# First attention as one straight program with GpSimd summing every denominator, and a softmax over heads that sums three planes

**Trace summary.** The page is one execution under the profiler, slowest core; times in us unless marked ns, Lnnn a source line. Parts: engine busy times, 40 slices in busy tenths (PEclk is TensorE's granted clock), DMA queues, the critical chain, the costliest instruction groups (busy, mean ns, idle before and its releaser), DMA issues. The chain is left out here.

```text
span 3068.9 us, 34891 instructions
## 1 busy us (share of the span) xinstructions
PE 2572.8 (84%) x12325; PEld 998.0 (33%) x12325; DVE 2206.5 (72%) x1855; ACT 1674.6 (55%) x2130; POOL 826.1 (27%) x433
## 2 busy tenths in 40 slices
PE   6989898989898998848069998999999899988697
PEld 3444443434343443423012222222222222224353
DVE  4756665656665663463159999999999999985766
ACT  2443443434343443213069988999998999962101
POOL 1343434434353432002012222222222222221111
PEclk7999999989999998867579999999999999997797
DMA  1000000000000001000510010000011000000000
GB/s 53 6 1 5 1 5 1 5 1 5 6 0 6 0 2 75 1 0 5 159 42 25 26 29 25 25 25 25 25 30 26 25 25 25 25 13 13 1 0 14
DMA packets 73989, 59.84 MB, mean 19 GB/s; under 512 B 56864, under 2 KB 60704, under 8 KB 73120
## 3 DMA queue, kind: packets, MB, share of 16 engines
q1 hardware_dynamic: 73024, 55.33, 6.1%
q10 hardware_dynamic: 864, 3.15, 0.6%
HBM read 49.94 MB, written 11.53 MB: 20 GB/s over the span
## 5 line engine op out<-in xcount | busy, mean ns | idle before, releaser
L875 POOL TENSOR_TENSOR hs_exps<-hs_exps,hs_r_total 128x2048 f32<-128x2048 f32 x64 | 291.7, 4557 | 1006.4 <-ACT hs_r_total L1020 1006.4
L546 ACT ACTIVATE aa_probs<-aa_slot 128x1024 f32<-128x1024 f32 (+1 forms) x320 | 283.5, 893 | 508.7 <-PE aa_slot L455 255.5
L1002 ACT ACTIVATE hs_rounded<-hs_slot 128x1024 bf16<-128x1024 f32 x512 | 487.6, 1067 | 21.4 <-PE hs_slot L928 21.4
L1010 ACT ACTIVATE hs_exps<-hs_slot 128x1024 f32<-128x1024 f32 x512 | 476.4, 1051 | 14.4 <-PE hs_slot L928 13.8
L928 PE MATMUL hs_slot<-l1a_q_stack,hs_k_tile 48*128 48x512 bf16 x2048 | 354.7, 388 | 137.4 <-DMA hs_k_tile<-k_scratch 88.5
L1075 DVE TENSOR_TENSOR hs_exps<-hs_exps,hs_total 128x2048 f32<-128x2048 f32 x192 | 427.7, 2283 | 33.4 <-ACT hs_total L1017 33.4
L664 DVE TENSOR_REDUCE aa_part_max<-aa_slot 128x2 f32<-128x1024 f32 (+3 forms) x288 | 298.5, 1084 | 78.5 <-PE aa_slot L432 77.5
L920 PE MATMUL hs_slot<-hs_maxima,net_w_neg_ident_bf 128*128 128x512 bf16 x1024 | 287.8, 384 | 67.2 <-DVE hs_maxima L1058 67.2
L453 PE MATMUL aa_slot<-aa_q_hi,aa_k_stack 128*128 128x512 f32 (+3 forms) x640 | 287.9, 450 | 38.3 <-DVE aa_part_max L664 25.0
L469 PE MATMUL aa_acc_y<-aa_probs,aa_values 128*64 128x512 f32 (+3 forms) x1280 | 311.2, 568 | 0.0
L579 POOL TENSOR_TENSOR aa_den_even<-aa_den_even,aa_probs 128x1024 f32<-128x1024 f32 (+1 forms) x104 | 223.4, 2148 | 275.3 <-ACT aa_probs L546 267.2
(11 more groups left out here) (208 smaller groups left out, 3092.7 us busy)
## 6 DMA issues: line engine op xcount, KB each, us to landing
hs_v_padded<-v_scratch SPq DMA_DIRECT2D x64, 256.0 KB, 2.9
hs_k_tile<-k_scratch SPq DMA_DIRECT2D x128, 96.0 KB, 3.1
l_w_ff_tw<-in_ff_tw SPq DMA_DIRECT2D x2, 2048.0 KB, 10.1
v_scratch<-ph_values_padded SPq DMA_DIRECT2D x1, 4096.0 KB, 20.7
part_scratch<-ph_parts SPq DMA_DIRECT2D x6, 512.0 KB, 4.0
k_scratch<-part_scratch SPq DMA_DIRECT2D x12, 256.0 KB
l1a_q_stack<-part_scratch ACTq DMA_DIRECT2D x12, 256.0 KB
aa_weights<-in_aa_pairs SPq DMA_DIRECT2D x8, 320.0 KB, 2.8
```

The costliest lines, as they stand in the source:

```text
L546: nc.scalar.activation(probs_of(sec, c, kt)[:, :, a:], sl[:, :, a:], ACT.Exp, scale=1.0 / 8.0).then_inc(act_read, 1)
L875: nc.gpsimd.tensor_tensor(e, e, rtot[:, None, :].broadcast_to([P, 4, CW]), ALU.mult).then_inc(pool_scaled, 1)
L1002: nc.scalar.activation(rounded[:, g % 2, places(j)], slot[:, no % SLOTS], ACT.Copy).then_inc(read, 1)
L1010: nc.scalar.activation(ex[:, g % 2, places(j)], slot[:, no % SLOTS], ACT.Exp, scale=scale).then_inc(read, 1)
```

**Old kernel.**

| what | us |
|---|---|
| time, median of 3 (lowest to highest) | 3045.55 (3036.89 to 3054.94) |
| the profiled execution: its own time / its span | 3070.78 / 3068.9 |
| TensorE, VectorE, ScalarE, GpSimd busy over the span | 2572.8, 2206.5, 1674.6, 826.1 |
| first attention, about | 73 to 1200 in the span |
| softmax over heads, about | 1585 to 2760 in the span |

**Computes.**

```python
# first attention
att = einsum('bhqd,bhkd->bhqk', rope(q), rope(k)) * 64 ** -0.5
att = softmax(where(causal_mask, att, -inf), axis=-1)
y = einsum('bhqk,bhkd->bhqd', att, v)           # then y @ W_out.T + b_out
# softmax over heads
scores = einsum('bqnd,bknd->bnqk', q, k) / sqrt(8)
attn = softmax(scores, axis=1)                  # axis of the 16 heads
out = einsum('bnqk,bknd->bqnd', attn, v)
```

**Change tried.** In the first attention the loop becomes one straight list of steps for all pairs, on every engine, with all waits on constants. The steps are taken by twos: two score blocks, then the two value blocks of two steps ago. GpSimd adds all key blocks of a chunk into one sum; VectorE's adds and the second operand of the ones product are gone. There are seven probability tiles for five. The denominator of a chunk is taken 4 steps after its last score, the output projection 6 steps after. In the softmax over heads VectorE's last fold adds three planes (0 to 2 with 4 to 6), and TensorE sums planes 3 and 7 by themselves, ahead of that fold, and the three folded ones behind it.

```diff
-PROBS = 5
+PROBS = 7
+DEN_LAG = LAG + 2
+OUT_LAG = LAG + 4
...
+    steps = [(p, c, kt) for p in range(PAIRS) for c in range(NC) for kt in range(4 * c + 4)]
...
+    for first in range(0, len(steps) + OUT_LAG, 2):
+        both = (first, first + 1)
+        plan += [("score", "act") + steps[i] for i in both if i < len(steps)]
+        plan += [("value", None) + steps[i - LAG] for i in both if LAG <= i < len(steps) + LAG]
+        for i in both:
+            if chunk_end(i - DEN_LAG):
+                plan.append(("den", "act") + steps[i - DEN_LAG][:2])
+            if chunk_end(i - OUT_LAG):
+                plan.append(("out", "dve") + steps[i - OUT_LAG][:2])
+            if i < len(steps):
+                plan += ahead.get(steps[i], [])
...
-        section_of(lead)
-        with eng.Fori(0, PAIRS - 1) as i:
-            section_of(body.within(i))
-        section_of(tail)
...
-                    if sec is not lead:
-                        pe.wait_ge(dve_read, sec.before("dve_read"))
-                        pe.wait_ge(act_read, sec.before("act_read"))
...
-                                nc.tensor.matmul(o, const["ones"][:, 0:KD], acc_p[:, c % 2, h], start=True, stop=False)
-                                last = nc.tensor.matmul(o, const["ones"][:, 0:KD], acc_d[:, c % 2, h],
-                                                        start=False, stop=True)
+                            last = nc.tensor.matmul(sl[KD * h:KD * h + KD, 0], const["ones"][:, 0:KD], den[:, c % 2, h],
+                                                    start=True, stop=True)
...
+                    if INCREMENTS["added"](step):
...
+                        elif c and kt == 1:
+                            nc.gpsimd.tensor_tensor(dst, probs_of((p, c, 0)), src, ALU.add).then_inc(added, 1)
+                        else:
+                            nc.gpsimd.tensor_tensor(dst, dst, src, ALU.add).then_inc(added, 1)
...
-                            nc.vector.tensor_tensor(dst, dst, src, ALU.add).then_inc(dve_added, 1)
...
+                def sum_first(g):
+                    pe.wait_ge(added, ADDS * g + 2)
...
+                    for i in (3, 7):
+                        nc.tensor.matmul(total[:], const["ident"][:], part[:, i], start=(i == 3), stop=False)
+                def sum_rest(g):
+                    pe.wait_ge(added, ADDS * g + 3)
+                    for i in range(3):
+                        last = nc.tensor.matmul(total[:], const["ident"][:], part[:, i], start=False, stop=(i == 2))
...
+                        if j == 1 and g + 1 < GROUPS:
+                            sum_first(g + 1)
                     if g + 1 < GROUPS:
-                        sum_up(g + 1)
+                        sum_rest(g + 1)
...
-                    nc.vector.tensor_tensor(part[:, 0:4], part[:, 0:4], part[:, 4:8], ALU.add).then_inc(added, 1)
+                    nc.vector.tensor_tensor(part[:, 0:3], part[:, 0:3], part[:, 4:7], ALU.add).then_inc(added, 1)
```

More of the change, by code:

```diff
@@ L147, with prepare, maxima, turn @@
 SLOTS = 3
-PROBS = 5
+PROBS = 7
 LAG = 2
+DEN_LAG = LAG + 2
+OUT_LAG = LAG + 4
 PAIR_COLS = 6 * P
-def pair_schedule(following):
+def prepare(p, c):
+    return [("rope", "dve", p, 1, c), ("rope", "dve", p, 0, c), ("v", "dve", p, c), ("hi", None, p, 1, c),
+            ("hi", None, p, 0, c), ("lo", None, p, 1, c), ("lo", None, p, 0, c)]
+def maxima(p, c):
+    return [("max", "dve", p, qt, g) for qt in range(4 * c, 4 * c + 4) for g in range(c + 1)]
+def turn(p, c):
+    return ("turn", "act", p, c)
@@ L164, in pair_schedule, with last_maximum, attention_schedule, place @@
+def last_maximum(p, c):
+    return maxima(p, c)[-1]
+def attention_schedule():
     ahead = {}
-    def place(c, kts, items):
+    def place(p, c, kts, items):
         for k, item in enumerate(items):
[L168 to L203, removed]
-    return plan
[L207 to L213, removed]
@@ L216 @@
[L216 to L228, removed]
-INCREMENTS = {
[L233 to L246, removed]
-}
@@ L250 @@
[L250 to L270, removed]
@@ L273, in attention_a @@
-def attention_a(nc, const, x, n, w_pairs, bias_pairs, value_bias, out_bias, trig):
[L280 to L289, removed]
-        section_of(lead)
-        with eng.Fori(0, PAIRS - 1) as i:
-            section_of(body.within(i))
-        section_of(tail)
+            ahead.setdefault((p, c, kts[k * len(kts) // len(items)]), []).append(item)
@@ new lines, in attention_schedule @@
+    for p in range(PAIRS):
+        place(p, 0, range(0, 4), prepare(p, 2))
+        if p:
+            place(p, 0, [1], [turn(p, 1)])
+        place(p, 1, range(0, 5), maxima(p, 2))
+        place(p, 1, range(4, 8), prepare(p, 3))
+        place(p, 1, [6], [turn(p, 2)])
+        place(p, 2, range(0, 8), maxima(p, 3))
+        place(p, 2, [10], [turn(p, 3)])
+        if p + 1 < PAIRS:
+            place(p, 3, range(4, 8), prepare(p + 1, 0))
+            place(p, 3, range(8, 10), maxima(p + 1, 0))
+            place(p, 3, range(9, 11), prepare(p + 1, 1))
+            place(p, 3, [11], [turn(p + 1, 0)])
+            place(p, 3, range(12, 16), maxima(p + 1, 1))
@@ new lines, in attention_schedule @@
+    steps = [(p, c, kt) for p in range(PAIRS) for c in range(NC) for kt in range(4 * c + 4)]
+    plan = prepare(0, 0) + prepare(0, 1) + maxima(0, 0) + [turn(0, 0)] + maxima(0, 1) + [turn(0, 1)]
+    chunk_end = lambda i: i >= 0 and i < len(steps) and steps[i][2] == 4 * steps[i][1] + 3
+    for first in range(0, len(steps) + OUT_LAG, 2):
[9 more added lines that the diff above has]
+                plan += ahead.get(steps[i], [])
@@ new lines, in attention_schedule, with added_with @@
+    return plan
+def added_with(step):
+    p, c, kt = step
+    return (p, c, 1) if c and kt == 0 else step
+INCREMENTS = {
+    "filled": lambda s: 1 if s[1] else 0,
+    "dve_read": lambda s: 1 if s[1] == "dve" else 0,
+    "act_read": lambda s: 1 if s[1] == "act" else 0,
+    "rotated": lambda s: 1 if s[0] == "rope" else 0,
+    "hi_done": lambda s: 4 if s[0] == "hi" else 0,
+    "lo_done": lambda s: 2 if s[0] == "lo" else 0,
+    "max_done": lambda s: 1 if s[0] == "max" and s == last_maximum(s[2], s[3] // 4) else 0,
+    "row_loaded": lambda s: 32 if s[0] == "turn" else 0,
+    "value_done": lambda s: 1 if s[0] == "value" else 0,
+    "added": lambda s: 1 if s[0] == "value" and added_with(s[2:]) == s[2:] else 0,
+    "y_done": lambda s: 1 if s[0] == "den" else 0,
+}
@@ new lines, with __init__, after @@
+class Counts:
+    def __init__(self, plan):
+        self.at = {step: i for i, step in enumerate(plan)}
+        self.sums = {}
+        for sem, inc in INCREMENTS.items():
+            total = 0
+            self.sums[sem] = []
+            for step in plan:
+                total += inc(step)
+                self.sums[sem].append(total)
+    def after(self, sem, step):
+        return self.sums[sem][self.at[step]]
+def attention_a(nc, const, x, n, w_pairs, bias_pairs, value_bias, out_bias, trig):
+    plan = attention_schedule()
+    fills = [s for s in plan if s[1]]
+    fill_no = {s: i for i, s in enumerate(fills)}
+    scores = [s for s in plan if s[0] == "score"]
+    score_no = {s[2:]: i for i, s in enumerate(scores)}
+    after = Counts(plan).after
@@ L296, in first, with chunk_before @@
     def first(c, kt):
         return max(0, kt - 4 * c) * P
+    def chunk_before(p, c, back):
+        i = NC * p + c - back
+        return (i // NC, i % NC) if i >= 0 else None
     with ExitStack() as stack:
@@ L345, in attention_a, with slot_of, probs_of @@
         prepared = s.sem("ones_and_zeros_prepared")
[L346 removed]
         x_biased = s.sem("x_biased")
         hi_rows = {0: slice(0, KD), 1: slice(KD, P)}
[L351 to L355, removed]
+        def slot_of(step):
+            return slot[:, fill_no[step] % SLOTS]
+        def probs_of(step):
+            return probs[:, score_no[step] % PROBS]
         with nc.Block(no_gpsimd_drain=True) as block:
@@ L370, in _ @@
                 load_out(0)
[L372 to L390, removed]
+                for step in plan:
+                    kind, p = step[0], step[2]
+                    if kind == "turn":
+                        c = step[3]
+                        sp.wait_ge(act_read, after("act_read", step))
+                        if chunk_before(p, c, 1):
+                            sp.wait_ge(row_loaded, after("row_loaded", step) - 32)
+                        for h in range(2):
+                            dst = q_lo[h][KD:KD + 1, chunk(c)].rearrange("o (j q) -> o j q", j=4)
+                            sp.dma_start(dst.bitcast(F32), rows[4 * h:4 * h + 4, c % 2, :].bitcast(F32))\
+                                .then_inc(row_loaded, 16)
+                    elif kind == "v" and step[3] == NC - 1 and p + 1 < PAIRS:
+                        sp.wait_ge(dve_read, after("dve_read", step))
+                        sp.wait_ge(loaded, 48 * (p + 1))
+                        load(p + 1)
```

(7 more changed lines are left out.)

470 lines of the change are left out of this document (215 added, 255 removed).

**Estimate beforehand.** TensorE was taken to limit the first attention and VectorE the softmax over heads; 3045.6 less 108 (attention) and 47 (softmax) gave 2890 us, with 2815 to 2965 us 8 times in 10.

**Effect.** Slower: a run takes 0.87% more time than it did.

| | before | after |
|---|---|---|
| median, us (lowest to highest), 6 runs each | 3046.48 (3036.89 to 3059.47) | 3073.01 (3068.26 to 3080.92) |
| after / before (95% interval) | | 1.0087 (1.0058 to 1.0116) |
| profiled execution: own time / span, us | 3070.78 / 3068.9 | 3073.71 / 3071.9 |
| TensorE, VectorE, ScalarE, GpSimd busy, us | 2572.8, 2206.5, 1674.6, 826.1 | 2614.4, 1997.5, 1671.2, 1107.3 |
| first attention, first to last normalized product, us | 96.5 to 1195.5 (1099.0) | 96.3 to 1226.6 (1130.3) |

The kernel became slower by 0.87%. The attention lost 31 us, the softmax over heads gained 4; the unrelated work between the two varies from profile to profile (388 us before, 370 after), so a verdict comes from the ratios and a place from the stages. From here on a kernel is compared with the kernel before timed beside it.

What follows compares the result with a forecast made beforehand.

Steps and rivals of the forecast that it cites:

- a slower end: Whole kernel: GpSimd falls behind in every long chunk, 155 us a pair, 3111 us; chance of slower 0.04.
- Steps by twos halve the changes between scores and values: First attention: fewer 0.81 us stands of the load after each value block, 4 us gained over 20 pairs of steps.
- Half of TensorE's other slot waits go: First attention: of TensorE's other 7 us idle a pair, half goes as VectorE loses its adds, 3.5 us gained.
- The loop's turn: First attention: without the loop's barrier the next pair's blocks fill the idle weight loads, 6.6 us a pair gained.
- The second operand of the ones product: First attention: its passes on TensorE go, 3.4 us gained over four chunks of a pair.
- GpSimd slows the chain: First attention, last chunk: GpSimd's adds and subtractions take about as long as TensorE's work, 4 us a pair lost.
- the rival: First attention: GpSimd falls behind, TensorE waits for denominators and tiles and loses its clock; 3111 us, slower 0.04.
- the 108 us forecast for it: First attention: the whole forecast gain, 13.5 us a pair by 8 pairs.
- The softmax over heads, 47 us: Softmax over heads: whole gain, 37 us from the shorter fold and 10 from an earlier total.
- the fold's part: Softmax over heads: folding three planes of four saves a quarter of 2.292 us by 64 groups, 37 us on VectorE.
- The extra plane costs TensorE, which has room: Softmax over heads: the extra plane's work falls on TensorE, with no time charged for it.
- the 10 us forecast for a total that comes earlier: Softmax over heads: an earlier total closes some of VectorE's 60 us idle, 10 us gained.

**Why the prediction was wrong.**

The prediction was 2890 us, 155 us below the kernel before, with a slower end at 4 in 100. The kernel took 3073.01 us, 0.87% more. **The main cause is the order that taking steps by twos gives the maxima.** Two scores and two values now stand in one piece, and behind them up to four maxima in a row, on three PSUM slots. VectorE stands 2.7 to 3.0 us under the scores and values; then TensorE stands while VectorE takes its 1.2 us reductions one after the other. TensorE's weight loads waited 73 us for reductions in 800 us of the attention, 52 before, and the chunk that holds sixteen maxima went from 34.5 us, with TensorE at its higher level of 2.4 GHz throughout, to 46.1 us at a mean clock of 0.82. With one thing moved, the first step's blocks for later chunks (half of the maxima, and with them some projections and rows) from behind the values to between the scores and the values, the kernel took 2962.65 us instead of 3073.01. That is 110 us, or 14 us a pair, 103 of them in the attention's own length. Of these 103 us TensorE stands for 47; for the other 56 the same number of matmuls takes longer, at a mean clock of 0.91 against 0.95.

Step by step:

- **Steps by twos halve the changes between scores and values, 4 us a pair gained: this step failed.** It priced the twos by what they save TensorE and didn't ask what stands between the pieces. With steps taken by ones the kernel took 2962.66 us, by twos with the maxima spread 2962.65 us (0.9727 and 0.9698 of the kernel before), so the twos save nothing that was measured; as the change has them they cost 14 us a pair.
- **Half of TensorE's other slot waits go, 3.5 us a pair, since VectorE loses its adds: wrong in sign.** VectorE did become free, 483.6 to 354.4 us busy in 800 us of the attention, but TensorE's waits for its reductions rose from 52 to 73 us there. A slot comes free when the reduction that reads it is over, and with three slots and four reductions in a row that is soon the previous reduction in line, however idle VectorE was before. The prediction counted the load of the engine waited for, where it had to look at the order of its queue.
- **The loop's turn, 6.6 us a pair: right, and the clock gave more.** The unrolled program with nothing else changed took 2977.56 us, 75 us below the kernel before beside it; seven turns of 6.6 us are 46 us. In the two traces TensorE's standing time in the attention fell by 42 us, 96 to 54. The other 28 of the 69 us by which the attention became shorter are the same 4396 matmuls in 975 us for 1003, at a mean clock of 0.98 for 0.95.
- **The second operand of the ones product, 3.4 us a pair: it fits, but wasn't measured alone.** With the maxima spread and the rows of maxima sent one step earlier, putting it and VectorE's odd adds back cost 29 us; eight times 3.4 us are 27.
- **GpSimd slows the chain, 4 us a pair, or far more in the rival: not so.** GpSimd was busy 523 of 800 us in the attention, and TensorE waited for its sums once in the whole attention, 5.3 us. With the odd adds and the second operand given back to VectorE the change took 3071.84 us, nearly the same, and with the maxima spread all adds on GpSimd were the faster way by 29 us. The forecast of a slower end (GpSimd falls behind, TensorE waits for denominators and tiles and loses its clock) named the right direction and the lower clock, but the wrong engine: its mechanism did not occur.
- **Not priced at all: the later row of maxima.** The change sends the row that a chunk's scores need closer to that chunk: at the seventh step of the second chunk, where it was the fifth, and at the eleventh of the third, where it was the ninth. TensorE stood 54.3 us for these rows in 16 waits, two a pair; before, one wait of 2.7 us is on record. With the odd adds on VectorE and steps by ones, these later places and seven tiles for five made the attention 1078.8 us for 1029.6. With the maxima spread, one step earlier took the kernel from 2962.65 to 2942.17 us, 0.9625 of the kernel before. Of the 114 us that this version gains, some 105 are the attention's: the 108 us forecast for it could be had, in another order.
- **The softmax over heads, 47 us: the fold's part was right, the total's place on the chain was missed.** The fold did become 0.53 us shorter, 2.29 to 1.76, which is 34 us over 64 groups. But the kernel gained only 7 to 11 us (2948.89 to 2942.17 us in one pair of kernels, a ratio of 0.9963 with the new sum alone), and the stage itself 4 to 8 (1164.0 and 1167.3 us with the old sum, 1159.8 with the new). "The extra plane costs TensorE, which has room" was the wrong sentence. The total of a group is on VectorE's chain: its passes grew from 8 to 10 of 0.43 us, the time from the end of the fold to the start of the scaling from 5.06 to 5.57 us, and VectorE's wait for the total from 22.5 to 49.9 us in 1000 us. So the 10 us forecast for a total that comes earlier were wrong in sign: the four passes meant to go ahead of the fold started only 1.0 us before its end and held up the six behind it. Without the two planes that these four passes sum the kernel fell by 46 us.

What the clock has to do with it is shown by a run in the heads; in the attention only the busy times and granted clocks speak of it. With the maxima spread, the rows earlier and each plane summed in one rounded pass, the wait for the total nearly vanished (39.6 to 5.5 us in 800 us), yet the time stayed, 2938.76 for 2942.17 us: TensorE now stood 2.90 us in each group, its mean clock fell from 1.00 to 0.92, and VectorE waited for exponentials instead. With zero products in that standing time the clock was 0.99 and the kernel took 2892.85 us, 46 us less. The Trainium skill, "TensorE: Matmul & The Clock Gate", section "HAM oscillation — how this bites in real kernels", describes matmul bursts that start at the lower clock after every wait, there a wait for a transfer; the granted clocks of 0.92 and 0.99 agree with that. In the attention zero products took 19 us off the change by the ratios, but its mean clock went only from 0.91 to 0.92, and stayed at 0.82 in the chunk that was read. So about half of the loss there goes with slower matmuls (56 of 103 us against the kernel with the blocks spread, 38 of 102 against steps by ones), and that the standing alone makes them slow isn't shown.

**What to carry to other kernels.**

Where one engine fills a few slots that another empties, ask of a new order how many fills stand in a row: beyond the number of slots the filler walks at the emptier's pace, and the emptier's free time before the row is lost, so the filler's other work belongs between the fills. An engine with room by its busy share can still be on the chain: count the passes between the last input and the first use of the result. And where a shorter matmul chain brings nothing, look at the granted clock before giving it up; the time may have gone into idle gaps that work without effect can fill.

**What the runs showed of the hardware.**

- **Less work on TensorE cost the clock, and useless work brought it back.** 2942.17 us with two passes a plane at a clock of 1.00 in the heads, 2938.76 with one pass at 0.92, 2892.85 with one pass and fourteen zero products at 0.99.
- **A product of 512 columns of f32 is two passes of 0.43 us; the rounded type takes one of 0.23 us.** So it stands in the sum over heads at the higher level of the clock, by the spacing of the weight loads. Five planes are 4.3 us of TensorE, or 1.2.
- **GpSimd's adds slow VectorE's add of two SBUF tiles.** The rotation add took 692 ns on average in the kernel before, 893 in the change and 1151 by ones; in the version with spread maxima and earlier rows it took 830 ns, and 693 with the odd adds taken from GpSimd. The means mix two cases: by ones, the 41 adds of 64 that fell beside no GpSimd instruction took 693 to 694 ns, and the 23 that did 1.8 us on average. The Trainium skill, "SBUF — State Buffer", section "Who interferes with whom", says that a VectorE instruction with two SBUF inputs contends with GpSimd reading SBUF; these times agree. At 46 such adds in 800 us it cost little: 1151 less 692 ns are 21 us there on VectorE, which wasn't the limit, and the version by ones was among the faster ones.
